# A fused decoder layer: the first three pipeline steps written out with the weight preparation among them, and the last pair's products placed among the preceding pair's FFN products

## The diff under test

Steps 0 to 2 are no longer generated by the common step function: each engine has a list of its own, `early()`, that holds the work of those steps and the preparation of the weights. Loads are put in another order: the cross-attention weights go through ScalarE's queue in four transfers, the LoRA matrices in one, and `fw`, `bo` and `fbias` are issued between the transfers of the first pairs. The residual rows get a load of their own into `x0b` in phase 2, in each of the 16 pairs, and the add on GpSimd is done in place. The mean is taken off the rows of `la` and `fw` before `weff` is formed, with statistics on VectorE and an activation on ScalarE, in place of mean products of `weff` on TensorE and subtractions. The bias product is made in four column groups and folded by one product. In the last step of phase 4 the last pair's products stand between the FFN products of the pair before it, its copy `pt` is made in two halves, and its transposition in phase 5 uses another bank.

```diff
-            sp.dma_start(wo[:], io["L0_attn_Wo"].rearrange("(c p) n -> p c n", p=P)).then_inc(s["ld_vo"], 16)
-            sp.dma_start(bo[:], io["L0_attn_bo"].rearrange("(a n) -> a n", a=1).broadcast_to([P, D])).then_inc(s["ld_vo"], 16)
-
-            sp.dma_start(xwq[:], io["L0_xattn_Wq"]).then_inc(s["ld_x"], 16)
-            for k in range(2):
-                sp.dma_start(xwk[:, k, :], io["L0_xattn_Wk"]).then_inc(s["ld_x"], 16)
-                sp.dma_start(xwv[:, k, :], io["L0_xattn_Wv"]).then_inc(s["ld_x"], 16)
-                sp.dma_start(xws[:, k, :], io["L0_xattn_Wskip"]).then_inc(s["ld_x"], 16)
-
-            sp.dma_start(lw[:], io["L0_ffn_lora_weights"].rearrange("(n a) -> n a", a=1)).then_inc(s["ld_ffn"], 16)
-            for c in range(DC):
-                sp.dma_start(lb[:, c], io["L0_ffn_lora_B"][:, c * P:(c + 1) * P, :].rearrange("n p r -> p n r")).then_inc(s["ld_ffn"], 16)
-            sp.dma_start(la[:], io["L0_ffn_lora_A"].rearrange("n r d -> (n r) d")).then_inc(s["ld_ffn"], 16)
-            sp.dma_start(fw[:], io["L0_ffn_W"].rearrange("(c p) n -> p c n", p=P)).then_inc(s["ld_ffn"], 16)
-            sp.dma_start(fbias[:], io["L0_ffn_bias"].rearrange("(a n) -> a n", a=1).broadcast_to([P, D])).then_inc(s["ld_ffn"], 16)
+            sp.dma_start(wo[:], io["L0_attn_Wo"].rearrange("(c p) n -> p c n", p=P)).then_inc(s["ld_wo"], 16)
+            sp.dma_start(lw[:], io["L0_ffn_lora_weights"].rearrange("(n a) -> n a", a=1)).then_inc(s["ld_lora"], 16)
+            sp.dma_start(lb[:].rearrange("p n c r -> p n (c r)"),
+                         io["L0_ffn_lora_B"].rearrange("n (p c) r -> p n (c r)", c=DC)).then_inc(s["ld_lora"], 16)
+            sp.dma_start(la[:], io["L0_ffn_lora_A"].rearrange("n r d -> (n r) d")).then_inc(s["ld_lora"], 16)
...
+            def p2_load(n, u):
+
+                if has(n, u, 2):
+                    sp.wait_ge(s["x1"], done(n, u, 2))
+                    sp.nop(nofuse=True)
+                sp.dma_start(x0b[u][:], x_d[bass.ds((n * 2 + u) * P, P), :]).then_inc(ld_r[u], 16)
...
+            def early():
+
+                p0_load(1, 0)
+                sp.dma_start(fw[:], io["L0_ffn_W"].rearrange("(c p) n -> p c n", p=P)).then_inc(s["ld_fw"], 16)
+                p1_out(0, 0)
+                p1_in(0, 0)
+                sp.dma_start(bo[:], io["L0_attn_bo"].rearrange("(a n) -> a n", a=1).broadcast_to([P, D])).then_inc(s["ld_bo"], 16)
+                p2_load(0, 0)
+                sp.dma_start(fbias[:], io["L0_ffn_bias"].rearrange("(a n) -> a n", a=1).broadcast_to([P, D])).then_inc(s["ld_fb"], 16)
+                p1_out(0, 1)
+                p2_out(0, 0)
+                p1_in(0, 1)
+                p2_in(0, 0)
...
+                if n[2] is not None:
+                    p2_load(n[2], r)
...
+            def lora_rows():
+
+                pool.wait_ge(s["ld_lora"], 16 * 3)
+                nc.gpsimd.tensor_copy(lbc[:], lb[:].rearrange("p n c r -> p c n r")).then_inc(s["lbc"], 1)
+
+            def row_mean(j):
+
+                pool.wait_ge(s["wmv"], 1 + j)
+                nc.gpsimd.tensor_tensor(wneg[:, j:j + 1], wmv[:, j, 0:1], minus1[:], ALU.mult).then_inc(s["wneg"], 1)
...
+            def p2_residual(n, u):
+
+                if not has(n, u, 1):
+                    pool.wait_ge(s["cvec"], 1)
+                pool.wait_ge(ld_r[u], nth(n, 1))
+                nc.gpsimd.tensor_tensor(x0b[u][:], x0b[u][:], cvec[:], ALU.add).then_inc(s["x0b"], 1)
...
+            def early():
+
+                p0_rstd(0, 0)
+                up_weights()
+                masks()
+                p0_rstd(0, 1)
+                p1_q(0, 0)
+                p1_values(0, 0)
+                p0_rstd(1, 0)
+                lora_rows()
+                for j in range(1 + DC):
+                    row_mean(j)
+                p1_q(0, 1)
+                p1_values(0, 1)
+                p2_split(0, 0)
+                p2_residual(0, 0)
...
+            def center(j):
+
+                rows = la if j == 0 else fw[:, j - 1]
+                act.wait_ge(s["wneg"], 1 + j)
+                nc.scalar.activation(rows[:], rows[:], ACT.Identity, bias=wneg[:, j:j + 1]).then_inc(s["wc"], 1)
...
+                if final(n, u):
+                    act.wait_ge(s["pT_first"], 1)
+                    nc.scalar.copy(pt[:, 0], W[0][:, 0:512]).then_inc(s["e1_first"], 1)
+                    act.wait_ge(s["pT"], done(n, u))
+                    nc.scalar.copy(pt[:, 1], W[0][:, 512:1024]).then_inc(s["e1"], 1)
+                else:
+                    act.wait_ge(s["pT"], done(n, u))
+                    nc.scalar.copy(pt[:].rearrange("p b n -> p (b n)"), W[0][:]).then_inc(s["e1"], 1)
...
+            def early():
+
+                p0_xT(0, 0)
+                value_weights()
+                p1_lat(0, 0)
+                cross_weights()
+                p1_qT(0, 0)
+                p1_c(0, 0)
+                p0_xT(0, 1)
+                out_weights()
+                p1_lat(0, 1)
+                for j in range(3):
+                    center(j)
+                out_bias()
+                p1_qT(0, 1)
+                p1_c(0, 1)
+                lora_coef()
+                for j in range(3, 1 + DC):
+                    center(j)
+                p0_xT(1, 0)
+                p2_max(0, 0)
+                for k in range(3):
+                    ffn_weights(k)
...
+            def row_stats(j):
+
+                if j == 0:
+                    dve.wait_ge(s["ld_lora"], 16 * 3)
+                elif j == 1:
+                    dve.wait_ge(s["ld_fw"], 16)
+                rows = la if j == 0 else fw[:, j - 1]
+                nc.vector.bn_stats(wst[:, j], rows[:]).then_inc(s["wst"], 1)
+                dve.wait_ge(s["wst"], 1 + j)
+                dve.nop(nofuse=True)
+                nc.vector.bn_aggr(wmv[:, j], wst[:, j]).then_inc(s["wmv"], 1)
...
+            def early():
+
+                p0_norm(0, 0)
+                halves()
+                p0_xn(0, 0)
+                p0_norm(0, 1)
+                value_weights()
+                p0_xn(0, 1)
+                p1_qc(0, 0)
+                p0_norm(1, 0)
+                row_stats(0)
+                p0_xn(1, 0)
+                for j in range(1, 1 + DC):
+                    row_stats(j)
+                p1_qc(0, 1)
+                p2_max(0, 0, 1)
+                p2_max(0, 0, 0)
+                lora_b()
+                out_bias()
+                p2_max(0, 1, 1)
...
+                    if final(n[4], r):
+                        p4_rmat(n[4], r)
...
+                if n[4] is not None and final(n[4], r):
+                    p4_x2(n[4], r)
...
+            def out_bias_parts():
+
                 for c in range(DC):
-                    ins = mm(M[3][:], vbd[:, c].rearrange("p h j -> p (h j)"), wo[:, c], start=(c == 0), stop=(c == DC - 1))
-                ins.then_inc(s["mout_ps"], 1)
-                for c in range(DC):
-                    ins = mm(M[2][:], bvT[:, c:c + 1].broadcast_to([P, P]), wo[:, c], start=(c == 0), stop=(c == DC - 1))
-                ins.then_inc(s["cvec_ps"], 1)
+                    ins = mm(M[2][32 * c:32 * c + 32, :], bvT[:, c:c + 1].broadcast_to([P, 32]), wo[:, c], start=True, stop=True)
+                ins.then_inc(s["cvec4_ps"], 1)
+
+            def out_bias():
+
+                pe.wait_ge(s["cvec4"], 1)
+                pe.wait_ge(s["xw"], 1)
+                mm(M[1][:], fold[:], cvec4[:], start=True, stop=True).then_inc(s["cvec_ps"], 1)
...
-            def ffn_mean():
-
-                pe.wait_ge(s["wT"], DC)
-                for k in range(DC):
-                    ins = mm(M[3][:], meanw[:], weff[:, k], start=(k == 0), stop=(k == DC - 1))
-                ins.then_inc(s["wmean_ps"], 1)
-
-            def ffn_centered():
-
-                pe.wait_ge(s["wcen"], DC)
...
+            def early():
+
+                pe.wait_ge(s["identf"], 1)
+                p0_xT(0, 0)
+                value_weights()
+                p1_lat(0, 0)
+                p1_qc(0, 0)
+                cross_weights()
+                pe.wait_ge(s["ident"], 1)
+                out_weights(0)
+                p1_cT(0, 0)
+                out_weights(1)
+                out_weights(2)
+                p0_xT(0, 1)
+                out_weights(3)
+                p1_lat(0, 1)
+                out_bias_parts()
+                p1_qc(0, 1)
+                p2_scores(0, 0, 1)
+                p2_scores(0, 0, 0)
+                p1_cT(0, 1)
+                lora_b()
+                out_bias()
+                p0_xT(1, 0)
+                p2_maxT(0, 0)
+                for k in range(3):
+                    ffn_weights(k)
+                p2_scores(0, 1, 1)
...
+                if n[4] is not None and final(n[4], r):
+                    p5_ffn(n[5], 1 - r, 0)
+                    p4_skip(n[4], r)
+                    p4_turn(n[4], r, 0)
+                    p4_turn(n[4], r, 1)
+                    p5_ffn(n[5], 1 - r, 1)
```

(195 more changed lines are left out.)

918 lines of the change are left out of this document (367 added, 551 removed).

## The program it belongs to

```python
x = x + attn(layernorm(x))          # 32 heads, latent queries (12) and keys/values (4)
x = x + xattn(layernorm(x), ctx)    # softmax over 128 context columns, 64 channels
x = x + ffn(layernorm(x))           # x @ W.T + bias + sum_n (x @ A_n.T) @ (B_n * coef_n).T
```

## Baseline

| | before |
|---|---|
| median of 3 runs | 315.72 us (315.41 to 316.52) |
| the profiled execution, its own time | 318.25 us |
| its span | 316.4 us |
| PE busy (TensorE products) | 278.9 us, 88% |
| DVE busy (VectorE) | 195.7 us, 62% |
| ACT busy (ScalarE) | 152.8 us, 48% |
| POOL busy (GpSimd) | 123.1 us, 39% |
| transfers: kernel's SyncE queue | 28706 packets, 18.27 MB |

### One profiled run, no edit

The page is one execution under the profiler, slowest core; times in us unless marked ns, Lnnn a source line. Parts: engine busy times, 40 slices in busy tenths (PEclk is TensorE's granted clock), DMA queues, the critical chain, the costliest instruction groups (busy, mean ns, idle before and its releaser), DMA issues.

```text
span 316.4 us, 7895 instructions
## 1 busy us (share of the span) xinstructions
PE 278.9 (88%) x2599; PEld 171.4 (54%) x2599; DVE 195.7 (62%) x420; ACT 152.8 (48%) x366; POOL 123.1 (39%) x334
## 2 busy tenths in 40 slices
PE   0497486797989999999999999999999998989775
PEld 0253364354747475656566565756565656454554
DVE  4405343435868586868686868677777767555532
ACT  1220134442565656556565747474746555554410
POOL 5303312330535353636263727363626252312302
PEclk9999589767999999999999999999999999999998
DMA  4861402021131313131313122222223211000000
GB/s 125 187 200 39 106 6 62 16 56 32 44 91 44 90 44 90 45 91 44 91 46 85 53 77 57 74 57 74 63 67 76 65 42 59 16 33 35 0 33 34
DMA packets 31338, 20.16 MB, mean 64 GB/s; under 512 B 22329, under 2 KB 24686, under 8 KB 31314
## 3 DMA queue, kind: packets, MB, share of 16 engines
q1 hardware_dynamic: 28706, 18.27, 21.2%
q10 hardware_dynamic: 2608, 1.58, 1.7%
HBM read 13.68 MB, written 6.16 MB: 63 GB/s over the span
## 4 chain that ended last, share of the span: by engine, by line
PE 72%; issue 9%; DVE 8%; POOL 4%; ACT 3%; DMA 2%; SPq 1%; ACTq 0%; POOLq 0%; DVEq 0%
PE bank L1184 17%; PE wide L1132 6%; PE bank L1111 5%; PE bank L1080 5%; PE bank L1155 4%; PE wide L1167 4%; PE wide L1143 4%; PE wide L1062 4%; PE bank L985 3%; PE bank L1087 2%; PE wide L1033 2%; PE bank L1177 2%; PE bank L1101 2%; DMA xin<-in_x 2%; ACT p L596 2%
## 5 line engine op out<-in xcount | busy, mean ns | idle before, releaser
L1184 PE MATMUL bank<-weff,x2T 128*128 128x512 f32 x120 | 60.9, 612 | 0.8 <-ACT x2s L649 0.8
L769 DVE TENSOR_REDUCE mx<-wide 128x16 f32<-128x1024 f32 x32 | 39.0, 1220 | 18.2 <-PE wide L1033 18.2
L596 ACT ACTIVATE p<-wide,zero 128x1024 f32<-128x1024 f32 x32 | 35.9, 1121 | 17.1 <-PE wide L1062 17.1
L383 POOL TENSOR_TENSOR ve<-mv,epsc 128x1 f32<-128x1 f32 x32 | 6.1, 190 | 95.8 <-DVE mv L812 95.8
L624 ACT ACTIVATE ex<-wide,nmx 128x128 f32<-128x128 f32 x128 | 34.6, 380 | 3.0 <-POOL nmx L458 2.7
L634 ACT ACTIVATE x1c<-x,nmean 128x512 f32<-128x512 f32 x16 | 11.6, 723 | 41.2 <-POOL nmean L451 41.2
L1184 PEld LDWEIGHTS bank<-weff,x2T 128*128 128x128 f32 x120 | 19.4, 190 | 21.2 <-issue 19.9
L805 DVE TENSOR_TENSOR x<-bank,x0b 128x512 f32<-128x512 f32 x16 | 11.1, 692 | 26.0 <-PE bank L1111 26.0
L399 POOL TENSOR_TENSOR x0b<-xin,cvec 128x512 f32<-128x512 f32 x16 | 20.3, 1269 | 13.4 <-DVE cvec L718 13.4
L471 POOL TENSOR_TENSOR x2b<-x2s,fbias 128x512 f32<-128x512 f32 x16 | 20.4, 1272 | 8.4 <-ACT x2s L649 8.4
L985 PE MATMUL bank<-identf,xn 128*128 128x128 f32 x64 | 12.5, 327 | 12.6 <-DVE xn L746 12.6
(11 more groups left out here) (147 smaller groups left out, 556.7 us busy)
## 6 DMA issues: line engine op xcount, KB each, us to landing
qst<-q_scr SPq DMA_DIRECT2D x96, 48.0 KB
out_y<-y SPq DMA_DIRECT2D x15, 256.0 KB, 2.0
xin<-in_x SPq DMA_DIRECT2D x14, 256.0 KB, 2.7
q_scr<-qpart SPq DMA_DIRECT2D x16, 96.0 KB, 2.0
wo<-in_L_attn_Wo SPq DMA_DIRECT2D x1, 1024.0 KB, 5.1
fw<-in_L_ffn_W SPq DMA_DIRECT2D x1, 1024.0 KB
cin<-in_ctx ACTq DMA_DIRECT2D x16, 64.0 KB, 2.0
xin<-in_x ACTq DMA_DIRECT2D x2, 256.0 KB, 2.9
```

The costliest lines, as they stand in the source:

```text
L596: nc.scalar.activation(p0[:, cols], W[k][:], ACT.Exp, bias=zero[:], scale=float(LAT) ** -0.5).then_inc(s[f"e0_{k}"], 1)
L769: nc.vector.tensor_reduce(mx0[u][:, :, half], W[k][:].rearrange("p (b h c) -> p b h c", b=2, c=S), AX_X, ALU.max)\
L1184: ins = mm(M[3][:, 0:D], x2T[u][:, c, :], weff[:, c], start=(c == 0), stop=(c == DC - 1))
```

## On the chip

The kernel now needs 5.4% less time.

The changed kernel takes 298.93 us (median of 4 runs, 298.03 to 299.76) against 316.12 us before (4 runs): a ratio of 0.9457, 95% interval 0.9419 to 0.9495, or 17.2 us less. The forecast was 298.2 us. The profiled execution took 298.84 us; its span is 297.0 us. All ratios in this document leave out runs over 1.5% above the fastest of their kernel, among them two of the four with the normalizations put back.

The account below looks back on a forecast made before the run. TensorE was taken to set the pace in steady steps, but in the first five to wait for transfers and chains of small operations. 315.7 - 9 - 6.5 - 2 = 298.2 us, range 291 to 306.

Parts of the forecast that it names:

- the largest: Opening, up to the start of step 3: step 3 starts at about 34 us instead of 43.20, 9 us earlier.
- The first half of that step: Opening: pair 0's query read waits behind the 1 MB FFN weight; reordered, pair 0's scores start about 4 us earlier.
- The second half: Opening: third pair's input load, at 30.06 to 32.64 us behind the residual add, is freed; no separate size given.
- The second term: Steps 3 and 4: 4.62 us of mean products vanish, plus a weight group and two subtractions; 6.5 us together.
- The third term: End: about 2.8 of 3.70 us of FFN products move behind or between the last pair's transpositions; counted 2 us.
- The way in which it might have become slower: Every pair's added residual load delays the queries' round trip, 1.3 us in 16 steps, giving 319 us; chance slower 0.04.

## Looking back

### Why the prediction was right, and which step was wrong

The time was right: forecast 298.2 us, measured 298.93 us, a ratio of 0.9457 (0.9419 to 0.9495). Of its three terms the largest had the right size and the wrong mechanism, so that the close hit is in part luck.

The main cause of the gain is that the opening keeps TensorE fed: step 3 starts at 34.1 us in place of 43.2. The prediction put these 9 us down to transfers: the read of pair 0's queries waits behind the 1 MB FFN weight, and the third input load waits for the residual add. The first half of that step failed. With the FFN weight and its bias moved behind the read, in the kernel before, the read began at 17.70 us in place of 22.13 and the time stayed the same (ratio 1.0005, 0.997 to 1.004): pair 0's scores stood behind some 9 us of weight products in TensorE's own list, until 27 us, whether their data was there or not. The second half was too large: with the input load freed alone the ratio was 0.9909 (0.9863 to 0.9954), or 2.9 us, step 3 started 1.3 us earlier in the traced execution, and the wait passed to GpSimd, whose list held pair 1's queries and pair 0's maxima ahead of the third pair's normalization.

What carries the opening is the order of the lists. With VectorE's, GpSimd's and TensorE's lists of the opening put back and every transfer left as changed, the kernel lost 6.05 us at the start of step 3, and its ratio went to 0.9669 (0.9613 to 0.9725), clear of the change's. Either part alone cost 2.4 us (normalizations behind the preceding pair's queries) or 2.9 us (weight products in one block ahead of pair 0's scores) at the start of step 3; by their times, 0.9495 (0.9437 to 0.9553) and 0.9529 (0.9488 to 0.957), neither is clear of the change. Another execution of the same opening had step 3 start 1.5 us earlier, at 32.60, so that these two sizes are rough and the 6.05 is not in doubt.

Once the lists are rewritten the order of the loads binds as well: with the FFN weight and two biases back at the head, step 3 started 4.0 us later (ratio 0.9574, 0.9509 to 0.9639, clear of the change's too), since the third input came 3.8 us later and VectorE's list runs through it. So the order of the loads needs the new lists: it gave nothing in the old ones. Both moves of transfers in the old lists, the freed input load above all, gave 4.2 us by the times (1.8 to 6.7) and no more than 1.3 us at the start of step 3 in the traced executions. Some 2 us of the 9.1 that no experiment isolates remain; the bias product in column groups (1.04 us for 3.60, but with a folding product of 1.92 us behind it, in a stretch at a granted clock of 0.50) and the fewer small transfers of weights are candidates, and were not tried alone.

The second term, 6.5 us for steps 3 and 4, measured 5.5 us between the two traces. Its core, the mean products with their 4.62 us on the chain, was taken at full price: with them put back into the changed kernel steps 4 and 5 grew by 2.35 us only (four subtractions went with them, where the prediction counts two), and steps 3 to 5 took 51.5 us, where six kernels without them took 47.8 to 49.2: about 2.9 us. In the changed kernel step 4 still ran at a granted clock of 0.64 on average, and with the products at 0.83; whether part of what they cost came back as clock one trace does not show. The rest of the 5.5 us is not isolated; a candidate is the weight group that moved from step 3 into the opening, 2.2 us of products in the kernel before.

The third term, 2 us at the end, is what the placement alone does: with it undone the stretch from the last pair's first cross-attention product to the end was 20.55 us, against 18.6 us with it. The two traces differ by 4.0 us there, and the kernel before ran its last 9 us at a clock of 0.81. In three variants of the kernel before, with the same end, it was 22.6, 21.1 and 21.1 us, the last at the full clock, so up to 1.5 us of the 4.0 belong to the clock of the traced execution, and are part of why the spans differ by 19.4 and the times by 17.2 us.

The way in which it might have become slower, 16 added loads that hold up the queries' round trip, did not come about. From step 5 to the last pair's cross attention the kernel took 211.6 us with them and 212.4 without, and TensorE's wait ahead of the scores went from 0.90 to 1.05 us.

### What to carry to other kernels

A transfer that comes late in a trace is no cost until the engine that wants it has nothing ahead of it in its own list; read what that engine did in the 10 us before, and look for engines that take turns (here 8.67 us in which VectorE and GpSimd did nothing, then 9.90 in which TensorE did a third). In this pipeline's opening the common step order put the next item's first phase behind the last one's later phases; write the opening out by hand, put each next item's first phase ahead, and cut one-time work into pieces that fill the first item's waits. Then test loads again, for an order that made no difference in the old lists made 4 us in the new ones.

### What the runs showed of the hardware

TensorE's two clock levels, 1.2 and 2.4 GHz, move costs about between executions. Step 4 of two kernels that differ only in their last steps had TensorE busy for 16.62 us at a granted clock of 0.64 in one execution and 11.66 us at 1.00 in the other, with the same 150 products: 5 us, of which the step's length showed 2.5 (18.73 and 16.24). In step 3, ahead of it, TensorE had been busy for 8.42 of 13.99 us at a clock of 1.00 in the first, and for 10.03 of 15.57 us at 0.89 in the second: there the low stretch lay earlier. The Trainium skill says, in "TensorE: Matmul & The Clock Gate", Part 1, that the number of products which one kernel runs at the slow clock changes from run to run, and their mean duration with it; these two executions agree.

The bias product took 3.60 us as eight passes of 128 columns and 1.04 us as eight passes in four groups of 32 columns, both in stretches at a granted clock of 1.00: 3.5 times faster. Timeline of the kernel before:

```profile
22.84 3.60 PE L940 MATMUL bank<-wo,vT 128*128 128x512 f32 x8
```

Timeline of the changed kernel:

```profile
18.24 1.04 PE L1066 MATMUL bank<-wo,vT 128*32 128x512 f32 x8
...
24.78 1.92 PE L1073 MATMUL bank<-cvec,fold 128*128 128x512 f32 x2
```

The last line is the product that folds the four groups into one; it ran at a granted clock of 0.50, and with it TensorE is busy for 2.96 us. The Trainium skill has, in "TensorE: Matmul & The Clock Gate", Part 3, 2.38 times for three column groups of 512-wide products: 0.79 for each group, and 0.87 here with four.

VectorE's normalization of 128x512 (`xn`, f32) took 0.54 us in the median of 16 and 1.63 us when GpSimd's add of 128x512 started 0.09 us behind it; the traces of the three variants of the kernel before show the same pair, at 1.63 to 1.64 us. Timeline of the kernel before, the pair 2 piece:

```profile
34.57 1.63 DVE L746 TENSOR_SCALAR xn<-xin,mv,rs 128x512 f32<-128x512 f32 x1 [0.94 <-POOL rs L385]
...
34.66 1.26 POOL L399 TENSOR_TENSOR x0b<-xin,cvec 128x512 f32<-128x512 f32 x1
```

The add itself took its usual 1.26 us. The Trainium skill describes, in "SBUF — State Buffer", "SBUF: two separate sides", a pair of SBUF ports that VectorE and GpSimd share: for certain kinds of VectorE operation, the engine that starts first has the pair for its whole instruction and the other is blocked. The 1.09 us by which `xn` grew are of the size of such a wait, but here the operation that grew is the one whose record starts first; that the ports are the cause is not shown.
